# Six dense token tiles in place of five, with dense units placed between the slot groups

## The edit

One more token tile, of chunk 1, is dense. The list of units interleaves dense units with slot groups (two for five groups). Within a step of the slot stage, a dense unit's first layer and a dense second layer stand in front of the next group's turning. ScalarE squares after the copy of a turned pair, VectorE empties the first pair of a leaving group ahead of the relu, and the adds of the last stage go 11 to five steps in place of 12.

```diff
-DENSE = (4, 1, 0, 0)
+DENSE = (4, 2, 0, 0)
-ADDS = (12, 5)
+FILL = (2, 5)
+ADDS = (11, 5)
@@ units()
-    slots = [("slots", g, 0) for g in range(GROUPS)]
-    return early + dense[:LEAD] + slots + dense[LEAD:], len(early)
+    out, n = early + dense[:LEAD], LEAD
+    for g in range(GROUPS):
+        out.append(("slots", g, 0))
+        if g * FILL[0] // FILL[1] != (g + 1) * FILL[0] // FILL[1] and g < GROUPS - 2:
+            out.append(dense[n])
+            n += 1
+    return out + dense[n:], len(early)
@@ ScalarE
+                if k + 2 < NU and UNITS[k + 2][0] == "slots":
+                    copy_slots(k + 2, 0)
                 if k < NU:
                     square(k)
-                if k + 2 < NU and UNITS[k + 2][0] == "slots":
-                    copy_slots(k + 2, 0)
@@ TensorE
+                kind = UNITS[k - 2][0]
+                if FIRST_SLOTS <= k <= LAST and UNITS[k][0] == "dense":
+                    first(k)
+                if FIRST_SLOTS <= k <= LAST and kind == "dense":
+                    second_dense(k - 2)
                 if k + 1 < NU and UNITS[k + 1][0] == "slots" and len(leaves[k + 1]) > 1:
                     turn_slots(k + 1, 1)
-                if 2 <= k < NU and k != LAST + 1:
+                if 2 <= k < NU and k != LAST + 1 and not (FIRST_SLOTS <= k <= LAST and UNITS[k][0] == "dense"):
                     first(k)
                 if k == COUNT_AT:
                     bases()
-                kind = UNITS[k - 2][0]
-                if kind == "dense":
+                if kind == "dense" and not FIRST_SLOTS <= k <= LAST:
                     second_dense(k - 2)
@@ VectorE
+                for i in leaving(k):
+                    if i != LAST:
+                        leave_slots(i, 0)
                 if k < NU and k != LAST + 1:
                     relu(k)
                 for i in leaving(k):
-                    for h in range(len(leaves[i])):
+                    for h in range(i != LAST, len(leaves[i])):
                         if not exit_by_act(i, h):
                             leave_slots(i, h)
```

## The computation

```python
xn = _layernorm(x, axis=-1)
# branch s
Q = relu(rope_rotate(xn @ W_Q)); H = tanh(Q + hh_b)
s = group_norm_rows(H, gn_weight, gn_bias)          # 32 groups of 8 channels
s = swapaxes(s, -2, -1).reshape(B, T, C)
# mixture of 32 experts, 6 for each token, and a shared expert of width 256
idx, w = _route(xn, Wr, br)     # sigmoid scores, best 4 of 8 groups, best 6 experts
gate = zeros((T, E)).at[tokens, idx].add(w)
for w1, w2, g in experts:
    acc += g[:, None] * (square(relu(xn @ w1.T)) @ w2.T)
shared = square(relu(xn @ Ws1.T)) @ Ws2.T
out = x + s * silu(shared + acc)
```

## The kernel as it stood

| | before |
|---|---|
| time, median of 3 runs (lowest to highest) | 337.85 us (337.31 to 339.77) |
| profiled execution: its time, span of the profile | 338.2 us, 336.4 us |
| TensorE matmul (PE), weight load (PEld) | 298.6 us (89%), 231.6 us (69%) |
| VectorE (DVE), ScalarE (ACT), GpSimd (POOL) | 229.4, 179.6, 203.5 us |
| mean granted TensorE clock | 0.972 |
| gathers of slot tiles, of results | 97, 66 |

### Profiler output for the unedited kernel

The page is one execution under the profiler, slowest core; times in us unless marked ns, Lnnn a source line. Parts: engine busy times, 40 slices in busy tenths (PEclk is TensorE's granted clock), DMA queues, the critical chain, the costliest instruction groups (busy, mean ns, idle before and its releaser), DMA issues.

```text
span 336.4 us, 6927 instructions
## 1 busy us (share of the span) xinstructions
PE 298.6 (89%) x2224; PEld 231.6 (69%) x2224; DVE 229.4 (68%) x585; ACT 179.6 (53%) x293; POOL 203.5 (60%) x226
## 2 busy tenths in 40 slices
PE   0578896699998989989999998999899999995995
PEld 0345663467776977868878896886676766784894
DVE  3766878969651377758768866677866675764774
ACT  3889695767433764665675675743444422213322
POOL 1865654470277777777777777402676777776640
PEclk9998997879999999999999999999999999997998
DMA  7455746721264366667767767546687767766552
GB/s 282 185 174 189 238 156 222 284 65 62 75 178 142 110 190 204 208 185 223 210 197 216 209 204 219 174 148 188 193 273 290 227 201 217 200 177 184 146 159 76
DMA packets 39651, 62.92 MB, mean 187 GB/s; under 512 B 5282, under 2 KB 25538, under 8 KB 39618
## 3 DMA queue, kind: packets, MB, share of 16 engines
q1 hardware_dynamic: 31794, 41.11, 36.9%
q0 software_dynamic: 7824, 21.38, 23.5%
HBM read 46.13 MB, written 16.33 MB: 186 GB/s over the span
## 4 chain that ended last, share of the span: by engine, by line
PE 54%; DMA 13%; POOL 8%; DVE 7%; ACT 7%; issue 6%; DVEq 2%; ACTq 1%
PE rot L960 12%; PE dp L988 10%; DMA yk<-ytab,slot 7%; DMA xgt<-xtab,ids 5%; PE rot L913 5%; PE hp L937 4%; POOL yk L623 4%; POOL xgt L614 4%; PE hp L949 3%; PE hp L951 3%; PE hp L950 3%; PE hp L939 3%; PE hp L938 3%; PE rot L973 2%; DVE hf L1245 2%
## 5 line engine op out<-in xcount | busy, mean ns | idle before, releaser
L614 POOL DMA_INDIRECT xgt<-xtab,ids x97 | 96.1, 991 | 43.4 <-issue 23.5
L680 ACT ACTIVATE hf<-hf 128x512 f32<-128x512 f32 (+2 forms) x74 | 45.8, 619 | 97.4 <-DVE hf L1245 72.6
L623 POOL DMA_INDIRECT yk<-ytab,slot x66 | 65.1, 986 | 43.8 <-DMA ytab<-late 18.3
L988 PE MATMUL dp<-w2s,hf 128*128 128x256 f32 x340 | 82.0, 385 | 3.6 <-issue 3.6
L988 PEld LDWEIGHTS dp<-w2s,hf 128*128 128x128 f32 x340 | 64.6, 193 | 15.0 <-issue 3.9
L694 ACT ACTIVATE xgt<-rot 128x1024 f16<-128x1024 f16 (+1 forms) x49 | 49.2, 1009 | 9.6 <-PE rot L913 9.1
L960 PE MATMUL rot<-w2s,hf 128*128 x194 | 51.3, 391 | 0.7 <-ACT xgt L694 0.6
L950 PE MATMUL hp<-xh,whi 128*128 128x512 f16 (+2 forms) x148 | 44.8, 322 | 0.0
L951 PE MATMUL hp<-xh,wlo 128*128 128x512 f16 (+2 forms) x148 | 44.7, 321 | 0.0
L949 PE MATMUL hp<-xh,whi 128*128 128x512 f16 (+2 forms) x148 | 44.6, 321 | 0.0
L1264 DVE SCALAR_TENSOR_TENSOR xs<-yk,wk,xs 128x256 f32<-128x256 f32 x66 | 31.9, 483 | 16.6 <-DMA yk<-ytab,slot 15.0
(11 more groups left out here) (162 smaller groups left out, 473.1 us busy)
## 6 DMA issues: line engine op xcount, KB each, us to landing
ytab<-late SPq DMA_DIRECT2D x48, 256.0 KB, 2.7
gate_bc<-gtab SPq DMA_DIRECT2D x40, 256.0 KB, 3.9
late<-in_w SPq DMA_DIRECT2D x17, 256.0 KB, 4.7
w2s<-in_w SPq DMA_DIRECT2D x8, 512.0 KB, 6.4
xs<-in_x SPq DMA_DIRECT2D x4, 512.0 KB, 5.6
xgt<-in_x SPq DMA_DIRECT2D x4, 512.0 KB, 6.2
out<-xgt SPq DMA_DIRECT2D x16, 128.0 KB, 3.6
xgt<-xtab,ids POOLq DMA_INDIRECT x97, 3.5
```

The costliest lines, as they stand in the source:

```text
L614: nc.gpsimd.indirect_dma_start(xg[:, a % XRING, :], None, xtab, bass.IndirectOffsetOnAxis(ids[:, a:a + 1], 0))\
L623: nc.gpsimd.indirect_dma_start(yk[:, n % KRING, :], None, ytab, bass.IndirectOffsetOnAxis(slot[:, n // K, n % K:n % K + 1], 0))\
L988: mm = nc.tensor.matmul(dp[:, q // 2, q % 2, :], hf[:, k % HRING, cols], w2s[:, e, :], start=(e == 0 and q % 2 == 0), stop=(e == N - 1), s ...
```

## On the chip

The edit cost 2.6% of the run time.

| | before | after |
|---|---|---|
| median (lowest to highest), 10 runs each | 338.12 us (336.63 to 339.77, and one run of 1024.77 that the ratio leaves out) | 346.81 us (345.0 to 348.71) |
| ratio of after to before, 95% interval | | 1.0256 (1.022 to 1.0293) |
| profiled execution: its time, span | 338.2, 336.4 us | 345.09, 343.3 us |

The change made the kernel 8.7 us slower.

The account below looks back on a forecast made before the run. It took TensorE to pace the slot stage, 39.91 of 40 us busy, with GpSimd's gathers level. From 337.85 us, 18.2 us net on TensorE's path less near 9 us given back made 347 us, range 338 to 353 us.

Parts of the forecast that it names:

- Eight units at 3.12 us, 25.0 us: On TensorE, eight more dense units at the last stage's cadence of 3.12 us each add 25.0 us.
- The slot stage grows by 18.2 us: TensorE's path: 25.0 us on for eight dense units, 6.8 us off for 1.5 slot groups, net +18.2 us.
- Six slot tiles less take off 1.5 x 4.50 us: In the slot stage, 97 slot tiles become 91, 1.5 groups' worth at 4.50 us each, 6.8 us off TensorE's path.
- the inserted units take off most of the 3.2 us of waits for gathers: Dense units between slot groups let gathers get ahead, so most of the 3.2 us of waits before turnings go.
- About 2 us for work issued under a dense unit: Work issued under a dense unit gives back about 2 us.
- 1.5 us ahead of the slots: In the placing ahead of the slots, one token tile less gives back 1.5 us.
- About 3 of the 3.6 us lost ahead of the dense second layers go: VectorE's adds delay the relu; 60 instead of 66 over the same 31 units save about 3 of 3.6 us.
- The other side, about 330 us: Gathers alone pace slot groups, eight units fill idle time, kernel about 330 us; chance of over 1% faster 0.14.

## Review

### Why the prediction was right, and where it was not

The main cause is the one that it named: one more dense tile puts eight more dense units on TensorE, and takes away slot tiles that are worth less. With the tile alone, in the kernel's old order, the kernel took 348.5 us, 9.5 us more than before on its chip. The eight units were worth 24.3 us where they stood in the last stage, 3.04 us each, and about 19.8 us where they stood between the slot groups. Against that, six slot tiles less shortened the slot stage by 10.8 us, and the work ahead of it by 2.6 us in the profile. TensorE sets the pace of the changed kernel's slot stage: with 10.2 us of matmuls left out of it, that stage fell by 10.1 us.

Point by point:

- *Eight units at 3.12 us, 25.0 us.* Held: 24.3 us. The 3.12 us was the cadence of units of 128-column products; those of the changed kernel with 256 columns stand 3.04 us apart, and the units that went between the groups, with 512 columns, 3.02 us.
- *The slot stage grows by 18.2 us less the 3.2 us of waits for gathers less 2 us of hidden work, so 13.0 us.* Held in size: 131.9 became 144.1 us, 12.2 more. The waits for gathers went to 0.0 us.
- *Six slot tiles less take off 1.5 x 4.50 us, and the inserted units take off most of the 3.2 us of waits for gathers.* Together some 10 us, near the 10.8 us that the slot stage lost with the tile alone. But the second part came by another way: in that kernel, with no unit inserted, turnings already waited only 0.6 us for gathers. The gathers had six fewer to do (116.2 us from the first to the last, 124.4 us before) and a start 3.0 us longer ahead of the turnings. The prediction did see that the gathers ran level with TensorE: with 10.9 us of matmuls left out of the slot stage of the kernel before, that stage lost only 1.9 us.
- *About 2 us for work issued under a dense unit.* Too small: by the estimate from the profiles some 4.5 us of the eight units were hidden. With the tile in both kernels, moving eight units from the last stage to between the groups took the kernel from 348.5 to 343.08 us.
- *1.5 us ahead of the slots.* The first turning came 3.8 us earlier in the changed kernel, 2.6 us with the tile alone. It moved by up to 2.5 us between profiles of kernels that do the same work up to there, so this stays rough.
- *About 3 of the 3.6 us lost ahead of the dense second layers go, since fewer adds hold up the relu.* This step failed. These 3.6 us were one gap, and the changed kernel still shows it with 2.5 us. Only the 1.1 us between were made by adds: before, the relu started 1.2 us after the first layer's matmuls had ended, behind two adds, and in the changed kernel 0.2 us after. The rest is the handover of the PSUM accumulator dp from chunk 0 to chunk 1 (below). The last stage shortened by 1.5 us in all.
- *The order within a step was given no price.* It has one. With TensorE's order new and the rest old, the kernel took 347.26 us; with TensorE's old and the rest new, 343.07 us on the same chip. In the profiles the slot stage is 1.3 to 2.5 us longer in TensorE's new order. A wait fits that: TensorE stands still ahead of the slot groups' second layer for ScalarE's copies of turned pairs, 4.0 us in place of 1.4 us.
- *The other side, about 330 us, if the gathers alone paced the slot groups.* The eight units would then have found room inside the groups. They found some 4.5 us of 24.3.

So the sum held partly because its errors cancelled: too little for what the filling hides and for the stretch ahead of the slots, too much for the last stage, and nothing put on for the order.

The accumulator's handover, in the timeline of the changed kernel:

```profile
285.98 0.69 DVE L1256 SCALAR_TENSOR_TENSOR hf<-hp,gate_bc 128x512 f32<-128x512 f32 x1 [0.24 <-PE hp L957]
```

```profile
286.70 0.63 ACT L686 ACTIVATE hf<-hf 128x512 f32<-128x512 f32 x1 [2.41 <-DVE hf L1256]
287.24 1.07 ACT L721 ACTIVATE xs<-dp 128x512 f32<-128x512 f32 x2
```

```profile
288.40 3.31 PE L994 MATMUL dp<-w2s,hf 128*128 128x256 f32 x7 [2.46 <-issue]
```

The first second layer of chunk 1 may only start when ScalarE has copied chunk 0's sums out of dp. ScalarE has that copy behind the square of the unit whose first layer TensorE has just ended, so TensorE stands still for relu, square and copy. It starts 0.09 us after the copy ends (287.24 + 1.07 = 288.31). The profile puts the gap down to "issue"; what it was is read from the code and from the other engines' timeline. The kernel before has the same sequence at 305 us, with the relu held up by two adds ahead of it:

```profile
303.30 1.07 DVE L1264 SCALAR_TENSOR_TENSOR xs<-yk,wk,xs 128x256 f32<-128x256 f32 x2
...
304.88 0.69 DVE L1245 SCALAR_TENSOR_TENSOR hf<-hp,gate_bc 128x512 f32<-128x512 f32 x1 [0.52 <-issue]
...
307.31 2.05 PE L988 MATMUL dp<-w2s,hf 128*128 128x256 f32 x4 [3.59 <-issue]
```

No run moved the copy, so what it would bring is open.

### What to carry to other kernels

Price a trade of work between two methods by the cadence at which each repeats on the engine that paces the stage, and read at each stage how close the next engine stands behind: here a new dense unit cost its full 3.04 us in one stage and about 2.5 us in the other. A matmul row that is busy 96% of a stage does not tell whether TensorE paces it; taking matmuls out of the stage, in the kernel before and in the kernel after, does. Before a difference between two stages is put down to the units that moved, look for what else moved with them, and at the granted clock of both. Filler work between two steps can hide a copy that the second waits for, and putting it ahead of both may uncover that copy.

The Trainium skill, "Perfetto Trace Analysis", section "Optimization Strategy", says that interleaving stages bound by different engines may help. By that rule, placing dense units of the last stage between the slot groups, where the gathers ran level with TensorE, should gain, and the runs agree: with the sixth dense tile in both kernels, 348.5 us became 343.08 us.

### What the runs showed of the hardware

- A high busy share of TensorE does not show that it sets the pace. In the slot stage it was busy 126.67 of 131.9 us in the kernel before and 140.15 of 144.1 us in the changed one; 10.9 us of matmuls fewer shortened the first by 1.9 us, and 10.2 us fewer shortened the second by 10.1 us. The Trainium skill, "Perfetto Trace Analysis", section "Identifying the Most-Contended Engine", says that the matmul busy share is no good measure of how close TensorE is to its limit; this case agrees.
- One gather of 128 rows of 1 KB keeps GpSimd for 0.946 us and the next follows 0.30 us later, 1.25 us in all. This pace was the same in every profile (shortest 940 to 942 ns, median 946 to 949 ns), and with 10.9 us of matmuls left out of the kernel before the gathers still took 124.5 us from the first to the last, against 124.4 us.
- The 2.46 us in which TensorE stood still at the handover cost more than themselves in this execution. The windows of the changed kernel ahead of it, at it and behind it:

```profile
280.00:285.00 5.00, 5.00 (x33) 4.26 (x32) 3.54 (x8) 1.57 (x3) 3.78 (x5) 1.00 0.59 169
285.00:288.40 3.40, 0.94 (x9) 0.62 (x8) 2.24 (x5) 1.60 (x3) 2.79 (x3) 1.00 0.66 168
288.40:292.00 3.60, 3.60 (x9) 2.71 (x10) 0.00 (x0) 0.00 (x0) 1.11 (x2) 0.53 0.61 198
292.00:297.00 5.00, 5.00 (x37) 4.38 (x35) 2.61 (x5) 0.94 (x2) 1.94 (x2) 1.00 0.22 68
```

The granted clock is 1.00 (2.4 GHz) up to the gap and 0.53 in the 3.6 us behind it, close to the lower level of 1.2 GHz; a second layer that lasts 1.73 us elsewhere in the chain took 3.65 us there, about 1.9 us more. That did not always follow: in another profile of the same kernel the gap was 2.47 us, and behind it the granted clock was still 1.00 and the second layer took 1.97 us.

```profile
289.37:292.00 2.63, 2.63 (x16) 2.25 (x17) 0.00 (x0) 0.00 (x0) 1.10 (x2) 1.00 0.77 255
```

In the seven profiles with this gap, 2.5 us long in each, the second layer behind it took 2.53 to 3.65 us in three, at granted clocks of 0.53 to 0.67, and 1.96 or 1.97 us in four. The kernel before has a gap of 3.59 us at the same place in the work; behind it the granted clock was 0.50 for 3.2 us, and matmuls of 128 columns started 0.11 us apart in place of 0.06 us. The Trainium skill, "TensorE: Matmul & The Clock Gate", section "Wait — 56ns, not 53.3ns?", gives 106.7 and 55.6 ns for such matmuls at the two levels; the trace agrees.
